# Attention of a vision block: the score buffer by the group's parity, and attention reading v where it lies

**Profiler page.** How to read it: one execution, slowest core, us unless ns; L and a number is a source line. 1 busy time by engine, 2 the same in 40 slices (tenths; PEclk the granted TensorE clock), 3 DMA queues, 4 the chain that set the end, 5 groups by cost and what they waited for, 6 DMA issues and landing times.

```text
span 622.5 us, 18842 instructions
## 1 busy us (share of the span) xinstructions
PE 550.2 (88%) x7924; PEld 498.8 (80%) x7924; DVE 463.0 (74%) x1359; ACT 327.2 (53%) x764; POOL 167.1 (27%) x198
## 2 busy tenths in 40 slices
PE   6965999999999968879999883599999999999997
PEld 3854887777777755659999883499999999999997
DVE  1735486687677662467888889899999999998750
ACT  2469676787666754255555452445545455353420
POOL 0024134433443342236444210202202112021020
PEclk9988599999999996999999876599999999999989
DMA  8980000000000000100000000000000000000000
GB/s 307 377 359 2 0 1 2 2 1 1 1 2 2 1 2 0 52 25 27 27 27 19 1 2 2 2 3 2 13 12 3 13 12 3 12 3 13 11 4 18
DMA packets 8555, 21.19 MB, mean 34 GB/s; under 512 B 1580, under 2 KB 6828, under 8 KB 7960
## 3 DMA queue, kind: packets, MB, share of 16 engines
q1 hardware_dynamic: 7464, 18.33, 8.1%
q10 hardware_dynamic: 1008, 1.68, 0.7%
HBM read 18.82 MB, written 1.18 MB: 32 GB/s over the span
## 4 chain that ended last, share of the span: by engine, by line
PE 55%; DVE 16%; issue 14%; POOL 9%; ACT 3%; DMA 2%; SPq 0%; DVEq 0%; POOLq 0%; ACTq 0%
PE ps L569 16%; PE ps L523 14%; PE ps L483 8%; PE ps L492 6%; PE ps L552 4%; POOL pn L1350 4%; POOL rinv L1342 3%; DVE sm L942 3%; DVE nmax L947 2%; PE ps L384 2%; POOL rinv L1344 2%; DVE msum L917 2%; DMA xT<-in_x_t 2%; PE ps L309 2%; ACT tables L681 1%
## 5 line engine op out<-in xcount | busy, mean ns | idle before, releaser
L523 PE MATMUL ps<-xh,tables 128*128 128x128 f16 x1152 | 103.1, 224 | 8.3 <-ACT picksT L851 5.5
L569 PE MATMUL ps<-ah,tables 128*128 128x128 f16 x1152 | 101.4, 220 | 0.7 <-DVE hT L1285 0.7
L523 PE MATMUL ps<-xl,tables 128*128 128x128 f16 x576 | 101.5, 224 | 0.0
L523 PEld LDWEIGHTS ps<-xh,tables 128*128 128x128 f16 x1152 | 92.2, 101 | 8.8 <-ACT picksT L851 5.7
L569 PE MATMUL ps<-al,tables 128*128 128x128 f16 x576 | 98.5, 220 | 0.0
L569 PEld LDWEIGHTS ps<-ah,tables 128*128 128x128 f16 x1152 | 89.5, 98 | 1.5 <-issue 0.8
L1444 POOL TENSOR_TENSOR al<-act_h,ah 128x2048 f16<-128x2048 f32 x9 | 36.5, 4060 | 198.0 <-ACT ah L840 198.0
L660 ACT ACTIVATE sm<-sm,nmax 108x108 f32<-108x108 f32 x176 | 65.5, 379 | 31.0 <-DVE nmax L947 31.0
L832 ACT ACTIVATE act_h<-ps,hscale 128x512 f32<-128x512 f32 x72 | 49.4, 688 | 56.8 <-PE ps L523 56.7
L840 ACT ACTIVATE ah<-act_h 128x2048 f16<-128x2048 f32 x18 | 34.4, 1912 | 65.0 <-DVE act_h L1273 65.0
L1342 POOL TENSOR_TENSOR rinv<-rmsv,half_neg 108x16 f32<-108x16 f32 x11 | 31.9, 2903 | 107.1 <-DVE rmsv L924 107.1
(11 more groups left out here) (154 smaller groups left out, 1147.7 us busy)
## 6 DMA issues: line engine op xcount, KB each, us to landing
tables<-in_down SPq DMA_DIRECT2D x1, 4096.0 KB, 28.1
tables<-in_up SPq DMA_DIRECT2D x1, 4096.0 KB, 35.7
xT<-in_x_t SPq DMA_DIRECT2D x6, 576.0 KB, 11.3
wqc<-in_ffn_wq SPq DMA_DIRECT2D x16, 128.0 KB, 2.0
out<-hT SPq DMA_DIRECT2D x9, 128.0 KB, 2.2
wq<-in_wq ACTq DMA_DIRECT2D x1, 1024.0 KB, 9.5
wo<-in_wo SPq DMA_DIRECT2D x1, 1024.0 KB, 18.8
tokw<-in_tok_w SPq DMA_DIRECT2D x6, 128.0 KB, 9.5
```

What stands on the lines that cost most here:

```text
L523: last = mm(ps[:, k % 2, i * 128:(i + 1) * 128], halves[:, k, part * WN + w0:part * WN + w0 + 128], x[:, f, ds(t * 128, 128)], start=f == ...
L569: last = mm(ps[:, 6 + f, 0:128], halves[:, WCH + 1 + c // HG, part * WN + w0:part * WN + w0 + 128], a[:, buf, c, :], start=c == 0 and n == ...
```

**Starting point.**

- time, median of 3 runs: 623.35 us (621.67 to 624.44)
- profiled execution: its own time, its span: 624.3 us, 622.5 us
- busy in the span: PE, DVE, ACT, POOL: 88%, 74%, 53%, 27%
- attention, one middle step (187.1 to 204.9 us, 17.80 us): PE, DVE, ACT, POOL busy: 16.30, 13.03, 12.99, 7.47 us
- granted TensorE clock in that step: 1.00 of full speed
- last step of attention (222.7 to 249.0 us): PE busy, granted clock: 19.51 of 26.30 us, 0.81

**Task.**

```python
q = _rmsnorm(q, q_norm_w)            # 16 heads of 64
k = _rmsnorm(k, k_norm_w)            # 4 kv heads, repeated 4 times
attn = einsum('bqhd,bkhd->bhqk', q, k) * scale + bias[None]   # bias: alibi, masked to a window
attn = softmax(attn, axis=-1)
out = einsum('bhqk,bkhd->bqhd', attn, v).reshape(B, L, 1024)
return out @ wo.T                    # 32 images of 36 tokens, dim 256
```

**Modification.**

`sm` gets a second half, chosen by the group's parity, and `add_bias` no longer waits for `pn_ready`. The wait moves to `invert_sums`, where it protects `pinv`: the inverse of group g is written once `normalise_p` of group g-1 has read the one before. `vcur` and its copy are gone; the attention product takes its weights from `vall` and waits for `v_ready`.

```diff
-        vcur = sb("vcur", [GT, KV_HEADS * HD], fp32, p1)
-        sm = sb("sm", [GT, KV_HEADS, REP, GT], fp32, p1)
+        sm = sb("sm", [GT, 2, KV_HEADS, REP, GT], fp32, p1)
...
             def attend_group(g):
-                pe.wait_ge(vcur_ready, g + 1)
+                pe.wait_ge(v_ready, g + 1)
...
-                    last = mm(ps[r0:r0 + 64, 4 + kv // 2, 0:REP * GT], vcur[:, kv * HD:(kv + 1) * HD],
+                    last = mm(ps[r0:r0 + 64, 4 + kv // 2, 0:REP * GT], vall[:, g, kv * HD:(kv + 1) * HD],
...
             def exps(g, kv):
-                    last = A(sm[:, kv, i, :], sm[:, kv, i, :], ACT.Exp, bias=nmax[:, kv, i:i + 1],
+                    last = A(sm[:, g % 2, kv, i, :], sm[:, g % 2, kv, i, :], ACT.Exp, bias=nmax[:, kv, i:i + 1],
...
-            def add_bias(g, kv, first=False):
-                if kv == 0 and not first:
-                    dve.wait_ge(pn_ready, g)
+            def add_bias(g, kv):
                 dve.wait_ge(score_ready[kv], g + 1)
-                V.tensor_tensor(sm[:, kv].rearrange("p i k -> p (i k)"), ps[0:GT, 4 + kv, 0:REP * GT],
+                V.tensor_tensor(sm[:, g % 2, kv].rearrange("p i k -> p (i k)"), ps[0:GT, 4 + kv, 0:REP * GT],
...
             def neg_max(g, kv):
-                V.reduce_max(nmax[:, kv, :], sm[:, kv], AX.X, negate=True).then_inc(max_ready[kv], 1)
+                V.reduce_max(nmax[:, kv, :], sm[:, g % 2, kv], AX.X, negate=True).then_inc(max_ready[kv], 1)
 
             def invert_sums(g):
                 dve.wait_ge(exp_ready, (g + 1) * KV_HEADS)
+                if g:
+                    dve.wait_ge(pn_ready, g)
                 V.reciprocal(pinv[:], psums[:]).then_inc(pinv_ready, 1)
...
-                P.tensor_tensor(pn[:], sm[:].rearrange("p a b k -> p (a b) k"), spread(pinv[:], 2, GT), ALU.mult).then_inc(pn_ready, 1)
-
-            def current_v(g, first=False):
-                pool.wait_ge(v_ready, g + 1)
-                if not first:
-                    pool.wait_ge(o_ready, g * 2)
-                P.tensor_copy(vcur[:], vall[:, ds(g, 1), :].rearrange("p o n -> p (o n)")).then_inc(vcur_ready, 1)
+                P.tensor_tensor(pn[:], sm[:, g % 2].rearrange("p a b k -> p (a b) k"), spread(pinv[:], 2, GT), ALU.mult).then_inc(pn_ready, 1)
```

More of the change, by code:

```diff
@@ L230, in vit_block @@
         max_ready = [sem(f"max_ready{g}") for g in range(KV_HEADS)]
-        exp_ready, pinv_ready, pn_ready, vcur_ready = sem("exp_ready"), sem("pinv_ready"), sem("pn_ready"), sem("vcur_ready")
+        exp_ready, pinv_ready, pn_ready = sem("exp_ready"), sem("pinv_ready"), sem("pn_ready")
         pt_ready, pt_copied_act, pt_copied_dve = sem("pt_ready"), sem("pt_copied_act"), sem("pt_copied_dve")
@@ L1009, in _, with softmax_step @@
             normalise_qk(0, first=True)
-            def softmax_step(g, first=False, projections=True, last=None):
+            def softmax_step(g, projections=True, last=None):
                 if projections:
                     layer_norm_variance(g + 1)
-                add_bias(g, 0, first)
-                add_bias(g, 1, first)
+                add_bias(g, 0)
+                add_bias(g, 1)
                 neg_max(g, 0)
-                add_bias(g, 3, first)
-                add_bias(g, 2, first)
+                add_bias(g, 3)
+                add_bias(g, 2)
                 neg_max(g, 1)
@@ L1060, in table_low @@
                                            ALU.mult, ALU.subtract).then_inc(low, 1)
-            softmax_step(0, first=True)
+            softmax_step(0)
             centre(2)
@@ L1365, in _ @@
             normalise_p(0, first=True)
-            current_v(0, first=True)
             inverse_roots(2)
@@ L1370, in _ @@
             normalise_p(1)
-            current_v(1)
             for i in range(2, NG - 1):
@@ L1374, in _ @@
                 normalise_p(i)
-                current_v(i)
             normalise_p(NG - 1)
-            current_v(NG - 1)
             pool.wait_ge(h2_ready, NG)
```

**Estimate beforehand.** VectorE's bias add waiting for GpSimd's pn was taken to hold back each group, with TensorE the limit afterwards. Savings of 10.8, 1.7 and 2.5 us made 15, shaded to 14: 609.3 us, range 604.5 to 615.5.

**Effect.** Faster: a run takes 3.0% less time than it did.

The changed kernel took 606.02 us (median of 4 runs, 603.12 to 607.38) against 623.89 us of the kernel before: a ratio of 0.970, 95% interval 0.964 to 0.976. Two further sets of six runs gave 0.970 again (0.966 to 0.974, and 0.968 to 0.973). The medians are 17.9 us apart; a ratio of 0.970, which is formed from all runs, is 18.8 us of 623.89. The profiled execution is the quickest of the four (603.12 us, span 601.3 us).

A forecast was written before the change was run, and what follows sets the result against it.

The forecast's parts named there:

- six middle steps: Six full periods in the middle of attention, from one group's scores to the next: 1.7 to 1.9 us saved each, about 10.8.
- The copy of v: GpSimd's copy of v, 0.40 us a group, ends no wait that matters; its loss was counted as nothing.
- TensorE remains: Middle groups of attention: TensorE, busy 16.30 of 17.80 us, can give back about 1.5 to 2 us a group, not 3.
- The new step: Period between groups' scores in middle attention: 15.9 to 16.1 us, after an early 15.81 us step whose bias add hardly waited.
- The step without a mean: Seventh period of attention, in which TensorE forms no mean: about 1.7 us saved.
- the end of attention: Last step, TensorE idling: most of the exponentials' 3.1 us wait before the copy of transposed probabilities goes, about 2.5 us.
- One microsecond off: Sum shaded from 15 to 14 us, since pn, beside the bias adds, must end before TensorE wants it, 4.2 us into the period.
- The strongest objection: GpSimd and VectorE disturb each other: if bias adds and maxima are held while pn runs, the time is about 626 us.
- the weaker point: VectorE's maximum reads SBUF, so it was thought likelier to be held beside pn than the bias add out of PSUM.

**Why the prediction was right, and where its sum was short.**

The forecast was 609.3 us, 14 us faster; measured were 606.0 us, 17.9 us faster by the medians and 18.8 us by the ratio of 0.970. Put in with what they measured, the terms of the forecast's sum give 18.2 us: 13.05 for 10.8 us in six middle steps, 2.36 for 1.7, 2.74 for 2.5, and no deduction for 1. The mechanism was right; each term was somewhat small, and all in the same direction.

The main cause: VectorE no longer waits for GpSimd's normalised probabilities before it adds the bias to the next group's scores. That wait was 3.1 us in a step of 17.78 us, and without it the step takes 15.60 us. With this one wait put back into the changed kernel, two buffers and all, the step took 17.76 us and the kernel 623.9 us, 1.001 of before.

1. "The copy of v counts as nothing." Right. Left out alone, it gave 623.4 us, 0.999 of before (0.996 to 1.001); kept beside the doubled buffer, it left the step at 15.60 us.

2. "TensorE remains, so a group gives back 1.5 to 2 us and not 3." Right in kind; it gave back 2.18 us. After the change TensorE is busy 15.60 of 15.60 us. With six of its matmuls a group taken away, the kernel before stayed at 17.75 us a step, and the changed one went to 15.02 us: TensorE did not bound before and does now, but a second chain (bias, maxima, norms, inverse roots, exponentials, copy of q) follows 0.58 us behind it, and the path from the bias adds to ScalarE's copy of the transposed probabilities only about 0.25 us: an operation that was held for 1.27 us on that path cost 1.02 us a step.

3. "The new step takes 15.9 to 16.1 us, read from an early step of 15.81 us in which the wait was absent by chance." The reading was right to 0.2 us, the margin added to it was not: 15.60 us (that early step itself, with scores at 83.78 after the change, took 15.71), so the six middle steps gave 13.05 us and not 10.8. The busy time of 16.30 us that stood in the table for TensorE was no floor for the step either. This is the largest term that was mis-sized, 2.2 us.

4. "The step without a mean 1.7 us; the end of attention 2.5 us, since a wait ahead of the copy of the transposed probabilities goes." The first was 2.36 us. At the end the part that the prediction named, from the last scores to the attention product behind that copy, took 9.54 us before and 6.80 us after, in each of three profiles: 2.74 us, so the term was about right. The two profiles differ by 4.15 us up to the last residual, but what lies behind the attention product varies with the granted clock: up to the last residual the changed kernel took 23.65, 25.29 and 26.89 us in its three profiles, at granted clocks of 1.00, 0.76 and 0.51 in the middle of it.

5. "One microsecond off, since the normalised probabilities must still be in time." Not needed: they ended 0.64 us before TensorE wanted them. With GpSimd's product made twice, 3.08 us more, TensorE waited 2.28 to 2.29 us for them in each of the six middle steps, and a step took 18.1 us where TensorE's clock held and 19.7 us where it fell.

6. The strongest objection was that GpSimd would hold VectorE, as an operation of 3.03 us before the change suggested, and the wait would come back. The holding is real, but the operations that now run beside GpSimd's product escape it: two bias adds took 1.12 us and a maximum 0.59 us, as before. I expected the bias add to pass for the right reason, its operand in PSUM, and called the maximum the weaker point without need. A tensor_tensor on 108x2 numbers with both operands in SBUF, put at that place, was held until GpSimd's product ended (1.42 us) and cost 1.03 us a step.

What stays open: in the profiled execution the third group's scores started 3.16 us earlier than before, and TensorE's granted clock was higher ahead of them (the second group's scores took 4.92 us before and 3.52 after). The change does not explain it: the kernel with the wait put back, which is no faster, had 2.71 us there. Behind the attention product of the last step, 1.41 us of the difference between the two profiles lie within what three profiles of the changed kernel differ by there. What sets the clock in these stretches was not tried.

The Trainium skill, "SBUF — State Buffer", section "Who interferes with whom", states that VectorE and GpSimd share a port pair as an exclusive lock, that a VectorE instruction with two SBUF inputs contends with a GpSimd instruction that reads SBUF, that tensor_scalar can contend in its two-port modes, and that tensor_reduce on trn2 never does. The traces agree on who is held: a tensor_scalar and a tensor_tensor on SBUF (1.42 us each) and, where they were moved beside GpSimd's product, two table operations (5.21 us in place of 2.47), but not the add out of PSUM (1.12 us for two) and the maximum (0.59 us). The ports and the mode themselves no run here shows.

**What to carry to other kernels.**

When one engine waits for another only because a buffer is still being read, double the buffer, but size the gain by what bounds the step next, best read from a step of the same trace in which the wait was absent by chance (15.81 us here, 15.60 came). Before work of VectorE is moved beside GpSimd's, look at where its operands lie: an add with one operand in PSUM and a maximum over SBUF ran beside GpSimd at full speed, while a tensor_scalar and operations with two SBUF tensors were held: two table operations moved there without need put off the bias adds by 2.3 us, in a kernel that, with other moves beside it, lost 5 us in all. Once TensorE has no gap, look for the next chain: taking away six of its matmuls a group, about 1.6 us of its time, gave 0.58 us and no more.

**What was not expected of the hardware.**

- The holding goes both ways. With the table parts moved beside it, GpSimd's product took 3.96 us in place of 3.08, and the two VectorE operations 5.21 us in place of 2.47.
- A tensor_tensor on only two elements a partition was held as long as a tensor_scalar, 1.42 us until GpSimd's product ended, and 0.15 us when that was not running.
- A late operand can cost TensorE more than the wait. With a wait of 2.28 to 2.29 us in each of six steps, two of them kept a granted clock of 1.00 and grew by 2.5 us; in the four others it was 0.91 and the step grew by 4.1 us; in one of them the projection after the wait took 2.59 us in place of 1.63.
- Where TensorE has gaps, the same kernel differs from profile to profile, along with the granted clock: from the last scores to the last residual 23.65, 25.29 and 26.89 us at 1.00, 0.76 and 0.51 between 215 and 222 us. The steps without gaps repeat within 0.02 us.
